# Wide self-attention: scores and maxima issued one pair ahead, and the shared-buffer items moved to other steps

### What does this kernel compute?

```python
B, T, C, H, D = 16, 256, 128, 16, 32        # batches, rows, channels, heads, head size
xn, yn = _ln(x, lnx_g, lnx_b), _ln(x, lny_g, lny_b)
q = jnp.einsum('bsc,hcd->bhsd', xn, wq)
k = jnp.einsum('btc,hcd->bhtd', yn, wk)
v = jnp.einsum('btc,hcd->bhtd', yn, wv)
a = jax.nn.softmax(jnp.einsum('bhsd,bhtd->bhst', q, k) * D ** (-0.5), axis=-1)
a = a * mask                                 # causal, applied after the softmax
o = jnp.einsum('bhst,bhtd->bhsd', a, v).transpose(0, 2, 1, 3).reshape(B, T, H * D)
x_out = x + o @ li1_w + li1_b                # an MLP follows, in another stage
```

### Which lines change?

For the wide attention alone: V0 of the first batch and the scores and maxima of its first pair are made ahead of the loop; in step p TensorE makes the scores of pair p + 1, behind the item of the step and ahead of the turns of pair p - 1, and VectorE its maxima at the head of the step. The items stand at other steps, V0 now in the batch ahead, and R1 in the first table; the waits of the item buffer follow the new order, which is V0(7) V1(0) Q1(1) K1(2) R0(2) R1(3) T(4) L(4) Q0(5) K0(6), with the step in brackets.

```diff
         if WIDE:
-            AT_A = {0: [("V0", 0)], 1: [("V1", 0)], 2: [("Q1", 0)], 3: [("K1", 0)], 4: [("L", -1)],
-                    5: [("T", 1)], 6: [("Q0", 1)], 7: [("K0", 1)]}
-            AT_B = {1: [("R0", -1)], 2: [("R1", -1)]}
+            AT_A = {0: [("V1", 0)], 1: [("Q1", 0)], 2: [("K1", 0)], 3: [("R1", -1)], 4: [("T", 1)], 5: [("Q0", 1)], 6: [("K0", 1)],
+                    7: [("V0", 1)]}
+            AT_B = {2: [("R0", -1)], 4: [("L", -1)]}
...
+        LEAD = WIDE
+
+        def following(t, s, p):
+            if p + 1 < PAIRS:
+                return t, s, p + 1
+            return None if last(t) else (t + 1, 1 - s, 0)
...
-            for n in ("T", "Q0", "K0"):
+            for n in ("T", "Q0", "K0", "V0") if LEAD else ("T", "Q0", "K0"):
                 take(n, 0, 0)
...
                 if WIDE:
-                    before = {"V0": [("K0", b + 1)], "V1": [("V0", b + 1)], "R0": [("V1", cap(b + 2)), ("L", b)],
-                              "Q1": [("R0", b), ("V1", b + 1)], "R1": [("Q1", cap(b + 2)), ("R0", b + 1)],
-                              "K1": [("R1", b), ("Q1", b + 1)], "L": [("K1", cap(b + 2)), ("R1", b + 1)],
-                              "T": [("L", b - 1), ("K1", b)], "Q0": [("T", b + 1)], "K0": [("Q0", b + 1)]}[n]
+                    before = {"V0": [("K0", b + 1)], "V1": [("V0", b + 1)], "Q1": [("V1", b + 1)], "K1": [("Q1", b + 1)],
+                              "R0": [("K1", cap(b + 2)), ("L", b)], "R1": [("R0", b + 1)], "L": [("R1", b + 1), ("T", cap(b + 3))],
+                              "T": [("R1", b - 1), ("K1", b)], "Q0": [("T", b + 1), ("L", b - 1)], "K0": [("Q0", b + 1)]}[n]
...
+            if LEAD:
+                scores(0, 0, 0)
...
             for t, s in batches(pe):
                 for p in range(PAIRS):
-                    scores(t, s, p)
+                    new = following(t, s, p) if LEAD else (t, s, p)
+                    if not LEAD:
+                        scores(t, s, p)
                     at(AT_A, t, s, p, make)
+                    new = following(t, s, p)
+                    if LEAD and new:
+                        scores(*new)
                     e = earlier(t, s, p, 1)
                     if e:
                         turn(*e)
...
+            if LEAD:
+                maxes(0, 0, 0)
             for t, s in batches(ve):
                 st.begin(t)
                 for p in range(PAIRS):
-                    maxes(t, s, p)
+                    new = following(t, s, p) if LEAD else (t, s, p)
+                    if new:
+                        maxes(*new)
```

### What did one profiled run look like?

One profiled execution on the slowest core, in us unless ns is written; L12 is line 12 of the kernel. 1 busy time (PEld: TensorE's weight loads), 2 busy tenths in 40 slices (PEclk: granted clock), 3 DMA queues, 4 the chain that ended last, 5 costly groups with the idle time before them and its releaser, 6 DMA issues. The chain is left out here.

```text
span 2807.6 us, 48563 instructions
## 1 busy us (share of the span) xinstructions
PE 2426.7 (86%) x16363; PEld 1806.7 (64%) x16363; DVE 1982.2 (71%) x3688; ACT 1630.2 (58%) x4542; POOL 1108.0 (39%) x1577
## 2 busy tenths in 40 slices
PE   5888888887977999988974997999999789998696
PEld 4666667666975666655642765666666567765585
DVE  6999999996235676767979453777776557767665
ACT  6777767762225777765654344787877256654211
POOL 4455785865641111102321312222221155532774
PEclk7999999989998999999995998999999889999798
DMA  8500000004750000000002100000000000000376
GB/s 334 228 1 1 6 10 5 12 9 141 223 169 13 2 2 2 2 3 14 1 1 42 33 1 19 2 1 2 1 2 1 27 1 1 1 1 13 98 228 198
DMA packets 74183, 129.78 MB, mean 46 GB/s; under 512 B 29129, under 2 KB 47633, under 8 KB 69842
## 3 DMA queue, kind: packets, MB, share of 16 engines
q1 hardware_dynamic: 62418, 103.46, 12.2%
q0 software_dynamic: 9216, 19.02, 1.9%
q10 hardware_dynamic: 2304, 4.20, 0.4%
HBM read 69.23 MB, written 57.41 MB: 45 GB/s over the span
## 5 line engine op out<-in xcount | busy, mean ns | idle before, releaser
L1218 DVE TENSOR_TENSOR_SCAN s_state<-s_decay,s_state 128x4096 f32<-128x4096 f32 x32 | 279.0, 8719 | 1.5
L1090 PE MATMUL s_ysumP<-s_state,ident 128*128 128x256 f32 x1024 | 253.9, 395 | 0.0
L2175 ACT ACTIVATE s5a_prob<-s5a_scoreP,s5a_nmax 128x256 f32<-128x256 f32 x512 | 235.5, 481 | 23.0 <-DVE s5a_nmax L2355 21.4
L930 ACT ACTIVATE s_decay<-s_delta,s_aneg 128x255 f32<-128x255 f32 x512 | 211.8, 495 | 53.1 <-POOL s_delta L756 53.0
L2175 ACT ACTIVATE s2s_prob<-s2s_scoreP,s2s_nmax 128x128 f32<-128x128 f32 (+1 forms) x512 | 208.2, 425 | 42.3 <-DVE s2s_nmax L2353 38.5
L1090 PEld LDWEIGHTS s_ysumP<-s_state,ident 128*128 128x128 f32 x1024 | 199.5, 202 | 27.3
L2355 DVE TENSOR_REDUCE s5a_nmax<-s5a_scoreP 128x4 f32<-128x1024 f32 x128 | 156.2, 1220 | 67.3 <-PE s5a_scoreP L2276 64.9
L997 PE MATMUL s_bcP<-s_bc,s_sel 96*128 96x256 bf16 x768 | 132.1, 310 | 66.9 <-DVE s_state L1228 48.3
L2353 DVE TENSOR_REDUCE s2s_nmax<-s2s_scoreP 128x2 f32<-128x256 f32 (+1 forms) x256 | 130.0, 550 | 76.0 <-PE s2s_scoreP L2271 73.7
L2366 DVE TENSOR_TENSOR s5a_probT<-s5a_probP,s5a_mask 128x768 f32<-128x768 f32 x128 | 122.5, 957 | 63.1 <-PE s5a_probP L2286 61.9
L1228 DVE TENSOR_TENSOR s_state<-s_state,s_bcP 128x1024 f32<-128x1024 f32 x128 | 149.4, 1215 | 17.9 <-PE s_bcP L997 15.8
(11 more groups left out here) (676 smaller groups left out, 6333.4 us busy)
## 6 DMA issues: line engine op xcount, KB each, us to landing
sorted<-blank SPq DMA_DIRECT2D x32, 1105.0 KB, 28.1
s_state<-in_m_w SPq DMA_DIRECT2D x40, 512.0 KB, 4.0
s5n_m_w<-in_m_w SPq DMA_DIRECT2D x40, 384.0 KB, 3.9
s_decay<-sorted SPq DMA_DIRECT2D x40, 130.0 KB, 2.8
s5n_m_xin<-sorted SPq DMA_DIRECT2D x40, 130.0 KB, 3.4
s4w_mats<-s_scratch SPq DMA_DIRECT2D x4, 1024.0 KB, 12.8
s_state<-parts SPq DMA_DIRECT2D x8, 256.0 KB, 6.7
s_state<-parts ACTq DMA_DIRECT2D x8, 256.0 KB, 7.2
```

The lines of the kernel that those rows point to most:

```text
L930: ins = nc.scalar.activation(decay[c][:, n, 1:], delta[:, c, 1:], ACT.Exp, scale=aneg[:, c, n:n + 1])
L1090: ins = nc.tensor.matmul(ysumP[:, c, :], ident[:], state[s][:, c, n, :], start=False, stop=(n == NS - 1))
L1218: nc.vector.tensor_tensor_scan(cells, flat(decay[c]), cells, 0.0, ALU.mult, ALU.add).then_inc(S["scanned"], 1)
L2175: ins = nc.scalar.activation(prob[i][:, h, a:b], scoreP[i][:, h, a:b], ACT.Exp, bias=nmax[:, p % 4, h, r:r + 1], accum_out=den[s][:, r, 2 ...
```

### How long did it take before?

| | |
|---|---|
| time, median of 3 runs | 2818.97 us (2815.36 to 2833.72) |
| profiled execution: its own time, span | 2809.36 us, 2807.6 us |
| busy over the span: TensorE, VectorE, ScalarE, GpSimd | 86%, 71%, 58%, 39% |
| first and last score matmul of the wide attention | 1730.6 us, 2168.1 us |
| from one batch's scores of pair 0 to the next batch's | 27.52 us (2034.21 to 2061.73) |
| turning one pair on TensorE, two pairs' values | 0.82 us, 0.86 us |
| a projection (Q, K or V), R, L and T on TensorE | 1.13 us, 0.66 us, 2.05 us, 0.44 us |
| ScalarE's copy of a projection, VectorE's addition of L | 0.60 us, 0.41 us |

### Did it help?

New time over old: 1.0195, so slower.

The changed kernel takes 2877.97 us (median of 10 runs, 2873.45 to 2880.53), against 2818.87 us for the kernel before (median of 10). The ratio is 1.0195, with a 95% interval of 1.0175 to 1.0216: the change makes the kernel 2% slower.

What follows compares the result with a forecast made beforehand. TensorE was taken to bound the stage; new waits of 15 x 1.5 + 14 x 1.3 + 14 x 0.6 = 49 us, less about 8 us of old ones, gave +41 us, 2818.97 to 2860 us, range 2838 to 2876.

Steps and rivals of the forecast that it cites:

- R1: Straight behind R0, it waits for VectorE's product of R0, behind a maximum and a copy: 1.5 us stall, 15 times.
- T: A step after R1, it waits for R1's product behind the same VectorE chain: 1.3 us stall, 14 times.
- Q0: Directly behind L, it waits for L's 0.41 us addition: 0.6 us of new wait, 14 times.
- The step that the saving side rested on: In the wide attention TensorE is the bound, so early scores give back at most 0.7 us a batch, about 10 us.
- The old waits: Waits of the kernel before in this stage: about 8 us of them vanish, taken off the new waits.

### Why was the prediction right, and where its sum fell short?

**What was predicted.** That TensorE bounds the wide attention; that issuing the scores one pair ahead can give back at most 0.7 us a batch; and that the item buffer then makes TensorE wait for VectorE at R1, at T and at Q0, since VectorE's program has a maximum and a copy ahead of the products: 2860 us, 41 more than before, in a range up to 2876. Measured were 2877.97 us, 59 more by medians, 1.0195 (1.0175 to 1.0216) as a ratio. The direction and the waits were right; the rise was too small by 18 us, as the sum had no term for the granted clock and none for the first batch, and the median lies 2 us above the range.

**The main cause.** The scores moved from ahead of each step's item to behind it, and with them went the matmuls that had stood between one use of the single item buffer and the next. R1 then follows R0 directly and waits 1.54 us, T waits up to 1.19 us for R1's product, Q0 0.60 us for L's addition: 3.33 us in a batch at full clock. VectorE is not short of time, it only has the product last in each step. With R0's product put ahead of the copy and R1's ahead of the maximum, and nothing else changed, R1's wait fell to 0.78 us, T's to none, and the kernel took 2839.69 us instead of 2877.97. With the items at their new places but the scores back ahead of them it took 2821.43 us, the same as before (ratio 0.9997, 0.9966 to 1.0028). With the scores one pair ahead and the items at their old places it took 2956.33 us in its one run. So it is the early scores that cost, and the moved items soften that.

**The step that the saving side rested on held.** The prediction said that the waits which the early scores take from ScalarE and VectorE are worth next to nothing, as TensorE bounds the stage. Before, TensorE was busy 402.78 of 409.00 us in this stage, and of that only the idle rest could come back. ScalarE's waits for the maxima, 19.4 us in sum before, are gone in the changed kernel, and the time rose.

**The waits, term by term.** R1 was put at 1.5 us and measured 1.54; T at 1.3, measured 1.19 at full clock; Q0 at 0.6, measured 0.60. The old waits were to vanish, worth 0.55 us a batch. They did vanish, but TensorE had been idle only 0.39 us a batch (busy 27.13 of 27.52 us), and at full clock it is now busy 27.42 us a batch with the same matmuls, 0.29 more; why is not shown. The net was 0.1 us: at full clock a batch takes 30.76 us against 27.52, 3.24 more. The prediction had 41 us over fourteen or fifteen batches, which is 2.8 a batch.

**The term that was missing: the granted clock.** The prediction took every matmul at its old duration. But the clock was 1.00 all through the steady part before, and behind the waits of the changed kernel it falls to 0.50, the lower of its two levels, for some microseconds: in one batch the scores behind R1 lasted 1.65 us and the turns 1.54, against 1.13 and 0.87 a step earlier. 8 of 14 batches are hit, each from the wait ahead of R1 on. The fourteen take 439.5 us where 14 x 30.76 would be 430.6, so the clock costs 9 us. With the products first, waits of 0.78 and 0.60 us remain and the clock stays at 1.00. When the gap ahead of R1 was filled with matmuls whose result nobody reads, the clock fell behind T's wait of 1.19 us instead, in 6 of 14 batches. With the scores early and the items at their old places, where waits of up to 1.71 us stand in a batch, it fell in all 14. The Trainium skill, on the page "TensorE: Matmul & The Clock Gate", section "A second HAM failure mode: psum-queue depth-cycling", tells of a kernel in which short, frequent idle times between groups of matmuls made the clock go back and forth between half and full, at a cost in throughput. The traces agree: 0.50 and 1.00 within one batch, 9 us in sum.

**The other missing term: the ends of the stage.** The prediction multiplied the steady batch. From the first T to the scores of the second batch the changed kernel takes 41.1 us, the old one 36.1. The clock accounts for them: TensorE reaches full clock 31.7 us behind its first T, before the change 18.4 us. From the start of scores to what follows takes 2.01 us at half clock and 1.06 at full, so 13.3 us more at half clock lose some 6 us, by this estimate. Why it takes longer is open. In the kernel with the products first, whose TensorE program is the same, full clock came 24 us behind the first T, so TensorE's new order alone doesn't set it. The end of the stage adds 2 us.

**The sum as the trace has it.** The stage grew by 61.3 us: 45 us are the longer batch at full clock (14 x 3.24), 9 us the clock in those fourteen, 7 us the first and the last batch. That the profiled execution was 71 us longer and not 59 comes from 10 us outside the stage, where nothing was changed.

### What carries over to other kernels?

When work is issued a step earlier to hide its latency, ask what it was hiding where it stood: here the scores were the cover under which another engine emptied a single buffer, and the engine that bounds the stage had no wait worth hiding. Where several users share one buffer, list for each neighbouring pair what the emptying engine has to do first in its written order, and what the filling engine has to do meanwhile; the difference is the wait, and putting the emptying instruction first in its step is the cheap cure (38 of 59 us here; the kernel was still 21 us slower than without the change). And price new waits on TensorE at more than their length where they are as long as those here (1.19 us and more), as the matmuls behind them may run at half clock.

### What did the runs show of the hardware beyond that?

The granted clock fell behind idle times of TensorE as short as 1.19 and 1.54 us, between stretches in which it was busy without a pause, and not in each batch: 8 of 14 with the changed kernel, 6 of 14 with the gap ahead of R1 filled, all 14 with the early scores and the items at their old places (waits up to 1.71 us), none of 14 with waits of 0.78 and 0.60 us. In the first two kernels the same waits recur in each batch, so the length of the wait alone does not decide it; the rest stays open.
